# A fused convolution, attention and expert kernel: the attention product with the softmax matrix stationary, its result used in token layout

## The edit

The product's operands change places: a 128 x 128 tile of s1 is stationary, u[:, k, :] moves, and each of the 8 token tiles of ps_att is built by its own matmul for each k. The result then stands in tokens x channels. The copies to xneg, the transposes of it and their places in the orders of ScalarE and TensorE are gone, as are their semaphores. VectorE reads ps_att directly; both of its residual operations now stand together behind the gates and before first_stats(0). The first product of the next image waits for them (s_yv) instead of for the copies. The output gets memory of its own, so that the wait for the store ahead of yv is dropped.

```diff
--- before.py
+++ after.py
@@ -169,10 +169,9 @@
         ci = [sb(f"ci_{p}", [P, T]) for p in range(2)]
         u = [sb(f"u_{p}", [P, T, C]) for p in range(2)]
         x1b = [sb(f"x1b_{p}", [P, T, C]) for p in range(2)]
-        xneg = sb("xneg", [P, HW])
 
         yv = sb("yv", [P, T, C])
-        outc = yv[:].rearrange("p t c -> p (t c)")
+        outc = sb("outc", [P, HW])
         l2st = sb("l2st", [P, T, 6])
         l2mv = sb("l2mv", [P, T, 2])
         l2ve = sb("l2ve", [P, T])
@@ -254,8 +253,6 @@
         s_att_ps = sem("s_att_ps")
         s_u_tokens = sem("s_u_tokens")
         s_x1b = sem("s_x1b")
-        s_xneg = sem("s_xneg")
-        s_xnegt_ps = sem("s_xnegt_ps")
         s_yv = sem("s_yv")
         s_l2st = sem("s_l2st")
         s_l2mv = sem("s_l2mv")
@@ -368,8 +365,6 @@
 
                 if c:
                     reader = (s_xnlo, NH * c.n + NH)
-                elif o:
-                    reader = (s_yv, NH * o.n + NH)
                 elif q:
                     reader = (s_t1b, NH * q.n + NH)
                 elif b:
@@ -407,10 +402,10 @@
                     pe.wait_ge(s_u_tokens, g.n + 1)
                     pe.wait_ge(s_a_tile, T * g.n + k + 1)
                     if k == 0:
-                        pe.wait_ge(s_xneg, NH * g.n)
-                    for h in range(NH):
-                        m = mm(half(ps_att, h), u[g.par][:, k, :], half(s1[k % RING], h),
-                               start=(k == 0), stop=(k == T - 1))
+                        pe.wait_ge(s_yv, NH * g.n)
+                    for t in range(T):
+                        m = mm(tile(ps_att, t), tile(s1[k % RING], t), u[g.par][:, k, :],
+                               start=(k == 0 and t % TPH == 0), stop=(k == T - 1), skip_group_check=True)
                     m.then_inc(s_att_ps, 1)
 
                 def ffn(g, t):
@@ -442,13 +437,6 @@
                     pe.wait_ge(*reader)
                     reader = (s_outc, NH * q.n + h + 1)
                     transposes(lambda t: t1[q.par][:, t, :], h).then_inc(s_out_ps, 1)
-
-                def misc_xneg(h):
-                    nonlocal reader
-                    pe.wait_ge(s_xneg, NH * w.n + h + 1)
-                    pe.wait_ge(*reader)
-                    reader = (s_yv, NH * w.n + h + 1)
-                    transposes(lambda t: tile(xneg, t), h).then_inc(s_xnegt_ps, 1)
 
                 def misc_z(h):
                     nonlocal reader
@@ -575,8 +563,6 @@
 
                 if c:
                     sim(3)
-                if w:
-                    misc_xneg(0)
                 if v:
                     attend(v, 1)
                 if q:
@@ -586,8 +572,6 @@
                 if o:
                     misc_gb(1)
                     ffn(o, 2)
-                if w:
-                    misc_xneg(1)
                 if a:
                     conv(a, 0, 9, 21)
                 if v:
@@ -659,11 +643,6 @@
                     act.wait_ge(s_rb_ps, NH * v.n + h + 1)
                     act.wait_ge(s_s_tile, T * v.n)
                     nc.scalar.copy(half(rbc, h), ps_misc[:]).then_inc(s_rb, 1)
-
-                def xneg_copy(h):
-                    act.wait_ge(s_att_ps, T * w.n + T)
-                    act.wait_ge(s_xnegt_ps, NH * w.n)
-                    nc.scalar.copy(half(xneg, h), half(ps_att, h)).then_inc(s_xneg, 1)
 
                 def out_copy(h):
                     act.wait_ge(s_out_ps, NH * q.n + h + 1)
@@ -753,12 +732,8 @@
                     exp_sim(1)
                 if b:
                     x1_copy(1)
-                if w:
-                    xneg_copy(0)
                 if q:
                     out_copy(0)
-                if w:
-                    xneg_copy(1)
                 if v:
                     exp_s(v, 2)
                 if o:
@@ -984,10 +959,8 @@
 
                 def attention_residual(h):
 
-                    dve.wait_ge(s_xnegt_ps, NH * w.n + h + 1)
-                    if q:
-                        dve.wait_ge(s_stored[h], 16 * q.n + 16)
-                    V.scalar_tensor_tensor(out=flat(yv, h), in0=ps_misc[:], scalar=-SCALE,
+                    dve.wait_ge(s_att_ps, T * w.n + T)
+                    V.scalar_tensor_tensor(out=flat(yv, h), in0=half(ps_att, h), scalar=-SCALE,
                                            in1=flat(u[w.par], h), op0=ALU.mult, op1=ALU.add).then_inc(s_yv, 1)
 
                 def attention_stats(h):
@@ -1150,6 +1123,9 @@
                     V.tensor_tensor(lg[:], logits[:, :, E:2 * E], lgp[:], ALU.add).then_inc(s_lg, 1)
                     two_largest()
                     gates()
+                if w:
+                    attention_residual(0)
+                    attention_residual(1)
                 if b:
                     first_stats(0)
                 if a:
@@ -1179,8 +1155,6 @@
 
                 if v:
                     scale_rows(3)
-                if w:
-                    attention_residual(0)
                 if o:
                     gate_experts(o, 1)
                 if v:
@@ -1197,8 +1171,6 @@
                     both_softmaxes(v, 3)
                 if ahead:
                     dve.wait_ge(s_gstats, ahead.n + 1)
-                if w:
-                    attention_residual(1)
 
                 if v:
                     scale_rows(4)
```

## The computation

```python
# x: (32, 128, 32, 32) fp32, so 32 images of 128 channels x 1024 positions
x = x + conv3x3(group_norm(x)) + bias
t = to_tokens(x)                                   # (32, 1024, 128)

v = layer_norm(t)                                  # u in the kernel
vn = v / max(norm(v), 1e-12)
sim = einsum('bnd,bmd->bnm', vn, vn) / 0.5
sim = softmax(sim, axis=-1)
sim = sim + softmax(sim, axis=-2)                  # A, 1024 x 1024 an image
x_neg = einsum('bnm,bmd->bnd', sim, v)             # the product that is changed
y = v - 0.1 * x_neg
t = t + layer_norm(y) * ln_weight + ln_bias

t = t + mixture_of_experts(layer_norm(t))          # 8 experts, the two largest gated
x = from_tokens(t)
```

## The kernel as it stood

| | before |
|---|---|
| time, median of 3 | 2343.41 us (2340.46 to 2344.3) |
| profiled execution: its time, its span | 2341.11 us, 2339.1 us |
| TensorE busy (matmul, weight load) | 1991.1 us (85%), 1386.0 us (59%) |
| VectorE busy | 2058.7 us (88%) |
| ScalarE busy | 1128.1 us (48%) |
| GpSimd busy | 1419.8 us (61%) |
| attention product L412, matmul | x1024, busy 491.6 us, mean 603 ns |
| attention product L412, weight load | x1024, busy 188.9 us, mean 195 ns |
| copy of ps_att to xneg L666 | 128x512, median 594 ns |
| transposes of xneg L428 | 128x128, median 273 ns |
| mean granted TensorE clock | 0.97 |

### Its profile

How to read it: one execution, slowest core, us unless ns; L and a number is a source line. 1 busy time by engine, 2 the same in 40 slices (tenths; PEclk the granted TensorE clock), 3 DMA queues, 4 the chain that set the end, 5 groups by cost and what they waited for, 6 DMA issues and landing times. The chain is left out here.

```text
span 2339.1 us, 32940 instructions
## 1 busy us (share of the span) xinstructions
PE 1991.1 (85%) x8512; PEld 1386.0 (59%) x8512; DVE 2058.7 (88%) x5226; ACT 1128.1 (48%) x2305; POOL 1419.8 (61%) x1351
## 2 busy tenths in 40 slices
PE   4799889899888988988889898888989888977656
PEld 3566666666666666666666666666666666654334
DVE  3378999999999999999999999999999999998863
ACT  1455545545555554555555454555545455554220
POOL 1123667667666666666666666666666666766555
PEclk9999999999999999999999999999999999999876
DMA  1000000000000000000000000000000000000000
GB/s 52 18 10 10 14 14 19 10 18 18 18 14 14 18 10 18 18 18 14 14 18 9 18 18 18 14 14 18 10 18 18 18 14 5 10 10 10 10 9 18
DMA packets 15454, 36.17 MB, mean 15 GB/s; under 512 B 2256, under 2 KB 2792, under 8 KB 15336
## 3 DMA queue, kind: packets, MB, share of 16 engines
q1 hardware_dynamic: 15336, 35.02, 4.1%
HBM read 18.24 MB, written 16.78 MB: 15 GB/s over the span
## 5 line engine op out<-in xcount | busy, mean ns | idle before, releaser
L841 POOL TENSOR_TENSOR prod<-prod 128x512 f32<-128x512 f32 (+2 forms) x768 | 906.9, 1181 | 222.2 <-DVE prod L1073 182.0
L412 PE MATMUL ps_att<-s,u 128*128 128x512 f32 x1024 | 491.6, 603 | 0.0
L649 ACT ACTIVATE es<-ps_sim 128x1024 f32<-128x1024 f32 x256 | 261.0, 1019 | 353.1 <-PE ps_sim L388 353.1
L655 ACT ACTIVATE fx<-s 128x1024 f32<-128x1024 f32 x256 | 271.1, 1059 | 281.5 <-DVE s L974 281.5
L982 DVE SCALAR_TENSOR_TENSOR s<-fx,ci,s 128x1024 f32<-128x1024 f32 x256 | 395.1, 1543 | 9.1
L1073 DVE TENSOR_TENSOR prod<-ps_ffn,gate 128x1024 f32<-128x1024 f32 x256 | 310.9, 1214 | 55.2 <-PE ps_ffn L423 35.6
L974 DVE TENSOR_TENSOR s<-es,rbc 128x1024 f32<-128x1024 f32 x256 | 352.8, 1379 | 0.3 <-ACT rbc L661 0.3
L421 PE MATMUL ps_ffn<-ewhi,zhi 128*128 128x512 f32 x512 | 239.7, 468 | 132.1 <-DVE prod L1073 132.1
L412 PEld LDWEIGHTS ps_att<-s,u 128*128 128x128 f32 x1024 | 188.9, 195 | 140.6 <-issue 127.7
L386 PE MATMUL ps_sim<-xnhi 128*128 128x512 f32 x512 | 250.6, 489 | 13.3 <-ACT es L649 13.3
L400 PE MATMUL ps_conv<-gnhi,cwhi 128*128 128x512 f32 x576 | 247.1, 429 | 12.1 <-issue 10.7
(11 more groups left out here) (118 smaller groups left out, 3600.8 us busy)
## 6 DMA issues: line engine op xcount, KB each, us to landing
xc<-x SPq DMA_DIRECT2D x32, 512.0 KB, 3.2
out<-yv SPq DMA_DIRECT2D x64, 256.0 KB, 2.0
es<-conv_w SPq DMA_DIRECT2D x1, 576.0 KB
es<-expert_w SPq DMA_DIRECT2D x1, 512.0 KB
ident<-identity SPq DMA_DIRECT2D x1, 64.0 KB
gmat<-group_mean SPq DMA_DIRECT2D x1, 64.0 KB
lnw<-ln_w SPq DMA_DIRECT2D x1, 64.0 KB
lnb<-ln_b SPq DMA_DIRECT2D x1, 64.0 KB
```

The lines of the kernel that those rows point to most:

```text
L412: m = mm(half(ps_att, h), u[g.par][:, k, :], half(s1[k % RING], h), start=(k == 0), stop=(k == T - 1))
L649: nc.scalar.activation(es[:, t, :], ps_sim[:], ACT.Exp, scale=INV_TEMP, accum_out=rsum[c.par][:, t:t + 1]).then_inc(s_e_tile, 1)
L655: nc.scalar.activation(fx[t % 2][:], s1[t % RING][:], ACT.Exp, accum_out=csum[g.par][:, t:t + 1]).then_inc(s_f_tile, 1)
L841: add(p[:, 0:n], p[:, 0:n], p[:, n:2 * n], ALU.add).then_inc(s_tree, 1)
```

## Forecast, written ahead of the run

The prediction took VectorE to bound the kernel. To 2343 us it added 16 us, 22 us for the lost residual slot less 6 us for waits that shrink elsewhere, giving 2359 us, range 2333 to 2395.

## Measured

Change in run time: +3.0%.

| | before | after |
|---|---|---|
| time, median (all runs) | 2341.93 us (2338.5 to 2344.3) | 2411.33 us (2409.5 to 2413.03) |
| ratio, 95% interval | | 1.0299 (1.0281 to 1.0316) |
| span of the profiled execution | 2339.1 us | 2407.6 us |
| mean granted TensorE clock, whole span | 0.970 | 0.938 |
| start of the 28th reciprocal of rinv | 1899.6 us | 1970.0 us |

The change makes the kernel 69 us slower. The loss builds up evenly: the 28th of the 32 reciprocals of rinv, one for each image, starts 70.4 us later than before, and the end comes 68.5 us later. Between the 6th and the 28th an image takes 68.3 us before and, up to the 28th, 71.3 us after: 3.0 us more.

The account below looks back on a forecast made before the run.

Parts of the forecast that it names:

- It fits in TensorE's slack: Attention product on TensorE: 2.2 us more for each image, about 1 us given back, fits in 7 us of slack.
- only move earlier: VectorE's two residual operations, 0.68 us each: both stay, so VectorE's own work doesn't shrink.
- The eight transposes removed give about 1 us back: TensorE, each image: dropping the transposes returns about 1 us of the 2.2 us that the short passes add.
- The pace of the short passes: Attention product on TensorE: 0.125 us for each 128-column piece, so 2.0 us for each k, 2.2 us more an image.
- The worse case named: Attention product: loads not hidden, 0.21 us a piece, 13 us an image, over 2500 us; held unlikely.
- The slot lost ahead of the product of expert tile 1: VectorE arrives 0.68 us sooner and waits nearly that much longer for GpSimd's add: 0.68 x 32 = 22 us.
- Six microseconds taken off for waits that shrink elsewhere: VectorE's other waits, the product's on TensorE among them, shrink: a quarter, 6 us, off the 22 us.
- The way to a faster kernel: TensorE queue without two transposes ends 2.5 us of product waits, 0.6 us an image: about 2325 us; faster 0.22.

Follow-up runs that it names:

- the last kernel: Changed kernel with useless matmuls in TensorE's waits, plus GpSimd's add of tile 7 of the oldest image moved before the coming image's norms: 2349.1 us, ratio 1.0010.
- another kernel: Changed kernel with both residual operations behind gve and two useless 512-column matmuls at each of the two places where transposes of xneg stood: 2379.1 us, ratio 1.0145.

## Looking back

### Why the prediction was wrong

The prediction was 2359 us in 2333 to 2395, and slower. The direction was right; the measured 2411 us lies outside, and most of the loss has a cause that the prediction didn't have.

**Main cause.** The change made TensorE's single waits longer (in sum they stayed: 203 us before, 205 after, between 300 and 2100 us). The granted clock then fell to half for about 3.4 us at a time, and VectorE, which bounds the kernel, waited for the late results. With 15 useless matmuls for each image put into those waits, and nothing else changed, the kernel took 2359.4 us instead of 2411.3 and had no stretch at half the clock between 400 and 1900 us, where the change has 47 and the kernel before 2. So 52 of the 69 us come and go with these stretches. The steady part of the traces says the same: an image takes 68.3 us before, 71.3 us with the change and 68.8 us with the waits filled. The amount of TensorE's work doesn't explain it: in that window TensorE is busy 1327 us with the change and 1333 us before, and with the same 15 matmuls just behind the waits the kernel took 2440.2 us, with 20 stretches left, 13 of them behind a wait for VectorE that had stayed at 2.5 us. That run was slower mostly because TensorE came late, so it doesn't price the stretches.

**"It fits in TensorE's slack", with the residuals that "only move earlier": the step that failed.** TensorE's idle time of some 7 us for each image was counted as free room, and what the move does to TensorE's waits was put at nothing. The idle time was in fact already cut into waits, most of them of up to 1.8 us, behind which the clock mostly held. The change moved both residual operations, 1.28 us together, ahead of gve, a value of the coming image's group norm for which TensorE waits, so this wait grew from 1.35 or 1.7 us to mostly 2.5 or 2.6 us. With the residuals behind gve, and all else as changed, the wait was 1.5 us at most, no stretch at half the clock stood behind it, and the kernel took 2384.7 us: this move brings 27 us. The wait ahead of expert tile 4 grew from 1.8 to 2.3 us, with 20 of the 47 stretches behind it; 11 more stand behind waits of 1.9 to 3.1 us at two other places. What each of these brings of the rest of the 52 us was not measured by itself.

**"The eight transposes removed give about 1 us back": no gain is seen; that it is a part of the loss is likely but not shown.** Less work between two waits on a slower engine can make the second wait longer. With four 512-column matmuls, 1 us, back where the transposes stood (and the residuals behind gve), the wait ahead of tile 4 fell from 2.3 to 1.8 or 1.15 us and the stretches from 29 to 16, but the time only from 2384.7 to 2379.1 us, within the uncertainty of the two. How the remainder divides between the missing transposes and a VectorE that arrives later stays open.

**The pace of the short passes: it costs even less than was taken.** For each k 2.0 us were taken instead of 1.72, so 2.2 us more for each image, all of it in TensorE's idle time. At full clock the 16 passes take 1.95 us and four long ones 1.88, by the same measure, which is 0.07 x 8 = 0.6 us for each image. With the operands alone put back, so that x_neg stands in the wrong layout and only the time is of use, the kernel took 2418.6 us, no less than 2411.3. The worse case named, loads that aren't hidden, didn't come.

**The slot lost ahead of the product of expert tile 1: right in its mechanism, too large in its size.** Before, one residual operation filled the time in which GpSimd finishes the add that this product waits for; moved away, it leaves VectorE waiting. That was to be the whole loss, 22 us. The wait for GpSimd's add did grow, from 0.30 us to 0.90 or 0.58 us, where "nearly 0.68 us more" was said. Its worth was read where the clock no longer falls: with GpSimd's add moved ahead of the coming image's norms the waits went from 24.4 to 0 us and the time from 2359.4 to 2349.1 us, so 10 us (14 by the ratios to the kernel before on the same chip). Every second image gained nothing, since VectorE's own operations took longer instead. That the predicted 2359 us equals the time without clock stretches is an accident of two sizes.

**Six microseconds taken off for waits that shrink elsewhere: the sign was wrong.** VectorE's waits for the expert matmuls grew from 15.6 to 25.9 us between 300 and 2100 us. With TensorE's waits filled, and the clock held, they were 14.7 us, so even then only 1 us went.

**The way to a faster kernel**, by a TensorE that is freed of the transposes and serves the expert tiles earlier (about 2325 us), didn't come: VectorE waited for the expert matmuls longer and not less, as just said.

Of the 69 us, then, 52 come with the half-clock stretches, 10 with the slot, and some 7 are left. The runs were on different chips, and the kernel before differs by up to 4 us between them. By the ratios to the kernel before on the same chip the parts are 54, 14 and about 2 us: the last kernel is at 1.0010 (0.9998 to 1.0021), so what is left without a measured cause may be nothing.

### What to carry to other kernels

Where TensorE waits for a slower engine, look at the length of each wait and not at the sum: moving even a microsecond of VectorE's work ahead of a value that TensorE waits for, and perhaps taking work out of TensorE's queue ahead of a wait too, can lower its clock for the microseconds that follow, and the bounding engine pays for that. When operations are moved earlier, put them behind what releases another engine, not ahead of it (27 us here). A test is cheap: put matmuls that add zero into the waits, and see what comes back (52 of 69 us here). Just behind the waits the same matmuls only cost (29 us more here).

### What the runs showed of the hardware

- The granted clock fell behind waits of 1.8 to 3.5 us in a TensorE that was busy 88% of the time, in pieces of about 3.4 us, sometimes 6.8. In the kernel before, waits of about 1.8 us came at least once in every image, with 2 such pieces between 400 and 1900 us; in another kernel 6 of 11 waits of 1.82 us had one behind them. What else decides is open.
- The same 128x512 operation of VectorE took 676 to 692 ns with one input in PSUM, and with both in SBUF 682 to 689 ns where GpSimd was in 128x8 operations or idle, and 1151 to 1785 ns beside its adds of 128x512 to 128x128. A copy from PSUM to SBUF that frees a bank can make the reader slower.
- A plain fp32 product cut into 128-column passes, each with its own load, runs as fast as with 512 columns: 1.95 against 1.88 us for 1024 columns.
